# A click-through tower with 39 lookup tables: the calls of the same operations in another order

### What does this kernel compute?

```python
e = jnp.stack([tbl_f[ids[:, f]] for f in range(39)], axis=1)   # 2048 x 39 x 64, float32
s = jnp.sum(e, axis=-1)
z = s[:, _ROW] * s[:, _COL]                                    # 741 pairs
h = jnp.concatenate([z, dense_ctx], axis=1)                    # 757
h = jnp.maximum(h @ W_top1 + b_top1, 0.0)                      # 512
h = jnp.maximum(h @ W_top2 + b_top2, 0.0)                      # 256
y = h @ W_top3
```

### Which lines change?

The lists of SyncE, VectorE, ScalarE and TensorE are written in another order. No function is changed, and none is called more or less often; GpSimd's list stays. On VectorE the first row sum, `sum_a(0, 0)`, comes first, and `sum_piece(1, 2)` and `split_middle(1)` ahead of `masks(1)` and the picks of chunk 1. The staging loads keep their order among themselves. The diff is long; shown are the first part of each list, and the same kind of exchange goes on through chunks 2 and 3.

```diff
--- before.py
+++ after.py
@@ -347,58 +347,58 @@
                 a, b = PIECES[q]
                 to_stage(GROUPS + i * len(PIECES) + q, (b - a) * DIM, mid_tables[i][:, a * DIM:b * DIM])
 
+            load_select()
             load_w1(0)
-            load_group(0)
-            load_select()
-            load_group(1)
+            for n in range(2):
+                load_group(n)
             load_w1(1)
-            for n in range(2, 5):
-                load_group(n)
-            save_shelves()
-            for n in range(5, 7):
+            for n in range(2, 7):
                 load_group(n)
             load_w1(2)
             load_piece(0, 0)
-            load_shelves(1, 0)
+            save_shelves()
             load_piece(0, 1)
+            for n in range(2):
+                load_shelves(1, n)
             load_mid_shelves(0)
-            for n in range(1, 3):
+            load_w1(3)
+            load_piece(0, 2)
+            load_piece(1, 0)
+            load_w1(4)
+            load_piece(1, 1)
+            load_shelves(1, 2)
+            load_w1(5)
+            save_slots()
+            load_mid_shelves(1)
+            for n in range(3, 5):
                 load_shelves(1, n)
-            load_piece(0, 2)
-            load_w1(3)
-            for n in range(2):
-                load_piece(1, n)
-            load_w1(4)
-            load_shelves(1, 3)
-            save_slots()
-            load_shelves(1, 4)
-            load_w1(5)
+            load_piece(1, 2)
             load_shelves(1, 5)
+            load_w2()
+            load_shelves(1, 6)
             load_slots(1)
-            load_shelves(1, 6)
-            load_w2()
-            load_mid_shelves(1)
-            load_piece(1, 2)
-            load_piece(2, 0)
+            for n in range(2):
+                load_piece(2, n)
             load_shelves(2, 0)
-            load_piece(2, 1)
-            load_shelves(2, 1)
...
                                          in1=h1_hi[:, m, cs].bitcast(F32), op0=ALU.max, op1=ALU.subtract
                                          ).then_inc(h1_lo_ready, 1)
 
+            sum_a(0, 0)
+            onehots(0, 0)
             middle_slots()
-            for n in range(2):
-                onehots(0, n)
-            split_w1(0)
-            for n in range(2, 6):
+            for n in range(1, 4):
                 onehots(0, n)
             split_groups(0)
-            sum_a(0, 0)
+            onehots(0, 4)
             masks(0)
-            split_w1(1)
-            pick(0, 0)
+            onehots(0, 5)
+            for n in range(2):
+                split_w1(n)
             onehots(0, 6)
             split_groups(1)
             sum_a(0, 1)
+            pick(0, 0)
             split_w1(2)
-            onehots(1, 0)
             pick(0, 1)
             sum_piece(0, 1)
-            for n in range(2):
-                multiply(0, n)
+            onehots(1, 0)
+            multiply(0, 0)
+            onehots(1, 1)
             mid_onehots(0)
             remainder(0, 0)
-            for n in range(1, 3):
-                onehots(1, n)
+            multiply(0, 1)
+            sum_a(0, 2)
+            split_w1(3)
+            sum_piece(0, 2)
+            split_middle(0)
+            remainder(0, 1)
             multiply(0, 2)
-            remainder(0, 1)
-            sum_piece(0, 2)
-            sum_a(0, 2)
-            split_middle(0)
+            pick_middle(0, 0)
             remainder(0, 2)
-            split_w1(3)
-            pick_middle(0, 0)
             sum_a(0, 3)
             split_a(0)
             sum_piece(1, 1)
             multiply(0, 3)
+            onehots(1, 2)
+            remainder(0, 3)
+            split_w1(4)
             onehots(1, 3)
-            remainder(0, 3)
+            split_w1(5)
             multiply(0, 4)
+            mid_onehots(1)
             onehots(1, 4)
-            split_w1(4)
-            onehots(1, 5)
-            split_w1(5)
             remainder(0, 4)
             sum_b(0)
             split_b(0)
+            sum_piece(1, 2)
+            multiply(0, 5)
+            for n in range(5, 7):
+                onehots(1, n)
+            remainder(0, 5)
+            split_middle(1)
+            split_w2()
             masks(1)
-            onehots(1, 6)
-            pick(1, 0)
-            multiply(0, 5)
-            split_w2()
-            remainder(0, 5)
-            mid_onehots(1)
-            pick(1, 1)
+            remainder_h(0, 0)
+            for n in range(2):
+                pick(1, n)
+            pick_middle(1, 0)
+            for n in range(1, 4):
+                remainder_h(0, n)
+            pick_middle(1, 1)
+            multiply(1, 0)
+            sum_piece(2, 1)
+            remainder(1, 0)
             sum_a(1, 0)
-            remainder_h(0, 0)
-            sum_piece(1, 2)
-            for n in range(1, 3):
-                remainder_h(0, n)
-            for n in range(2):
-                multiply(1, n)
-            remainder_h(0, 3)
+            multiply(1, 1)
+            sum_piece(2, 2)
+            remainder(1, 1)
+            for n in range(2):
+                onehots(2, n)
             sum_a(1, 1)
-            remainder(1, 0)
-            pick_middle(1, 0)
-            split_middle(1)
-            sum_piece(2, 1)
-            onehots(2, 0)
-            pick_middle(1, 1)
-            remainder(1, 1)
-            onehots(2, 1)
...
                 act.dma_start(out[:, c * CHUNK:(c + 1) * CHUNK].rearrange("o (q n) -> (o q) n", n=P),
                               y_sb[0:3 * LANE + 1:LANE, :]).then_inc(y_out, 16)
 
-            for n in range(17):
+            for n in range(13):
                 copy_shelf(n)
             round_w1(0)
-            for n in range(17, 28):
+            for n in range(13, 28):
                 copy_shelf(n)
-            round_w1(1)
-            for n in range(2):
+            for n in range(3):
                 copy_slots(n)
             copy_sums(0)
-            for n in range(2, 7):
+            for n in range(3, 7):
                 copy_slots(n)
-            for n in range(3):
+            copy_look(0, 0)
+            round_w1(1)
+            for n in range(1, 3):
                 copy_look(0, n)
             round_w1(2)
-            copy_look(0, 3)
             copy_sums(1)
-            copy_look(0, 4)
+            for n in range(3, 5):
+                copy_look(0, n)
             sum_piece(0, 0, 0)
             for n in range(5, 7):
                 copy_look(0, n)
             sum_piece(0, 0, 1)
             place_early(0)
             place_factor(0, 0)
-            copy_look(1, 0)
-            for n in range(2):
-                round_z(0, n)
+            round_z(0, 0)
+            round_w1(3)
             for n in range(2, 4):
                 sum_piece(0, 0, n)
+            copy_look(1, 0)
+            round_z(0, 1)
+            sum_piece(1, 0, 0)
             round_z(0, 2)
-            round_w1(3)
+            sum_piece(1, 0, 1)
+            round_w1(4)
...
                 if half != 0:
                     mm.then_inc(y_acc, 1)
 
-            for n in range(11):
+            for n in range(10):
                 spread(n)
             sum_group(0)
-            for n in range(11, 16):
+            for n in range(10, 14):
                 spread(n)
             sum_group(1)
-            for n in range(16, 20):
+            for n in range(14, 21):
                 spread(n)
             sum_group(2)
-            for n in range(20, 25):
+            for n in range(21, 25):
                 spread(n)
             sum_group(3)
             for n in range(25, 28):
                 spread(n)
-            spread_slots(0)
+            for n in range(3):
+                spread_slots(n)
             sum_group(4)
-            for n in range(1, 5):
+            for n in range(3, 6):
                 spread_slots(n)
             turn_sums(0)
-            for n in range(5, 7):
-                spread_slots(n)
+            spread_slots(6)
             sum_group(5)
-            for n in range(4):
+            for n in range(3):
                 lookup(0, n)
             sum_group(6)
-            lookup(0, 4)
+            for n in range(3, 5):
+                lookup(0, n)
             turn_sums(1)
-            sum_lanes(0, 0)
             for n in range(5, 7):
                 lookup(0, n)
+            for n in range(2):
+                sum_lanes(0, n)
+            select_first(0, 0)
+            for n in range(2):
+                select_second(0, n)
+            for n in range(4):
+                layer1(0, 0, n)
             lookup(1, 0)
-            sum_lanes(0, 1)
-            select_first(0, 0)
-            for n in range(3):
-                select_second(0, n)
-            for n in range(2):
-                layer1(0, 0, n)
-            lookup(1, 1)
-            for n in range(2, 4):
-                layer1(0, 0, n)
+            select_second(0, 2)
+            lookup_middle(0, 0)
             for n in range(3):
```

(338 more changed lines are left out.)

39 lines of the change are left out of this document (12 added, 27 removed).

### What does the profiler show before the change?

One profiled execution on the slowest core, in us unless ns is written; L12 is line 12 of the kernel. 1 busy time (PEld: TensorE's weight loads), 2 busy tenths in 40 slices (PEclk: granted clock), 3 DMA queues, 4 the chain that ended last, 5 costly groups with the idle time before them and its releaser, 6 DMA issues. The chain is left out here.

```text
span 280.6 us, 3228 instructions
## 1 busy us (share of the span) xinstructions
PE 173.0 (62%) x962; PEld 96.9 (35%) x962; DVE 140.2 (50%) x323; ACT 124.0 (44%) x474; POOL 125.7 (45%) x130
## 2 busy tenths in 40 slices
PE   1934000410013019669579977678869999999996
PEld 0100000000000004226335554444447655777583
DVE  3202100000000005599668859997959989976540
ACT  2723000200002025789466755734686766642442
POOL 6777777777777203471745756066720000000000
PEclk9997555555555555858956999999999999999999
DMA  7997116211151000996999999777698900000000
GB/s 241 360 395 242 26 28 221 56 23 28 28 173 28 14 0 13 291 407 207 316 230 367 396 389 267 185 276 298 145 353 301 377 1 5 3 3 0 0 2 0
DMA packets 14145, 47.00 MB, mean 167 GB/s; under 512 B 3756, under 2 KB 4780, under 8 KB 11312
## 3 DMA queue, kind: packets, MB, share of 16 engines
q1 hardware_dynamic: 9480, 42.47, 43.7%
q0 software_dynamic: 3968, 4.07, 6.4%
q10 hardware_dynamic: 680, 0.25, 0.4%
HBM read 46.53 MB, written 0.25 MB: 167 GB/s over the span
## 5 line engine op out<-in xcount | busy, mean ns | idle before, releaser
L413 POOL DMA_INDIRECT rows<-tab,idc x124 | 124.2, 1002 | 79.5 <-DVE a_sum L520 36.6
L1268 PE MATMUL ph<-z_hi,w_hi 128*128 128x512 f32 (+2 forms) x96 | 45.6, 475 | 0.7 <-issue 0.7
L799 ACT CAST shelf_b<-ph 128x512 bf16<-128x512 f32 x28 | 15.1, 611 | 69.2 <-remote 46.7
L1272 PE MATMUL ph<-z_lo,w_hi 128*128 128x512 f32 (+2 forms) x96 | 39.3, 409 | 0.0
L1269 PE MATMUL ph<-z_hi,w_lo 128*128 128x512 f32 (+2 forms) x96 | 39.2, 409 | 0.0
L889 ACT ACTIVATE stage<-stage 128x64 f32<-128x64 f32 x160 | 38.5, 246 | 0.0
L1239 PE MATMUL ph<-ids_h,bc 128*128 128x512 bf16 x28 | 12.8, 523 | 41.1 <-issue 17.8
L480 DVE TENSOR_SCALAR shelf_b<-shelf_b,fc 128x2048 bf16<-128x2048 bf16 x28 | 21.0, 758 | 32.8 <-issue 31.5
L889 ACT ACTIVATION_READ_ACCUMULATOR stage<-stage 128x1 f32 x160 | 30.6, 191 | 0.0
L1248 PE MATMUL ph<-ids_h,bc 128*32 128x512 bf16 x28 | 4.1, 607 | 40.8 <-ACT shelf_b L799 23.2
L457 DVE CAST tparts<-pb 128x160 bf16<-128x160 f32 x1 | 0.3, 324 | 50.7 <-PE pb L1091 50.7
(11 more groups left out here) (103 smaller groups left out, 260.0 us busy)
## 6 DMA issues: line engine op xcount, KB each, us to landing
shelf_b<-shelf_scratch SPq DMA_DIRECT2D x22, 512.0 KB
stage<-shelves SPq DMA_DIRECT2D x10, 1024.0 KB
stage<-shelves SPq DMA_DIRECT2D x5, 1088.0 KB
stage<-group SPq DMA_DIRECT2D x5, 1024.0 KB
slot_b<-slot_scratch SPq DMA_DIRECT2D x12, 224.0 KB
stage<-group SPq DMA_DIRECT2D x2, 1280.0 KB
rows<-tab,idc POOLq DMA_INDIRECT x124, 7.8
w_raw<-w SPq DMA_DIRECT2D x6, 256.0 KB
```

What stands on the lines that cost most here:

```text
L413: pool.indirect_dma_start(rows[:, n % ROW_RING, k, :], None, late_tables[k], bass.IndirectOffsetOnAxis(ap=idc[:, at:at + 1], axis=0)).then ...
L799: act.copy(shelf_b[:, f, :], SPREAD_BANKS[f % 3][:, :]).then_inc(shelf_copied, 1)
L1268: pe.matmul(ph[m][:, cs], hi, z_hi[0:n, k % ZRING, cs], start=(k == 0), stop=False)
L1272: mm = pe.matmul(ph[m][:, cs], hi, z_lo[0:n, k % ZRING, cs], start=False, stop=(k == KCH - 1 and half != 0))
```

### What were the times without the change?

| | before |
|---|---|
| median of 3 executions | 285.7 us (282.72 to 287.68) |
| profiled execution: time, span | 282.44 us, 280.6 us |
| TensorE matmul busy | 173.0 us (62%) |
| VectorE busy | 140.2 us (50%) |
| ScalarE busy | 124.0 us (44%) |
| GpSimd busy | 125.7 us (45%) |
| mean granted TensorE clock | 0.811 |
| HBM | 46.53 MB read, mean 167 GB/s |

### What was predicted before the run?

The prediction took GpSimd's long run of gathers, holding TensorE back, to bound the front. It summed 285.7 + 6.2 + 1 - 5 = 288 us, with a range of 279 to 297 us.

### Faster or slower?

Change in run time: +3.9%.

| | before | after |
|---|---|---|
| median of 10 executions | 285.03 us (281.54 to 290.52) | 297.01 us (292.54 to 300.98) |
| profiled execution: time, span | 282.44 us, 280.6 us | 291.82 us, 290.0 us |
| mean granted TensorE clock | 0.811 | 0.788 |

The kernel after is slower by a factor of 1.0391, with a 95% interval of 1.0309 to 1.0472. The factors here leave disturbed executions out, so they need not be the quotient of two medians.

What follows compares the result with a forecast made beforehand.

Steps and rivals of the forecast that it cites:

- What bounds the front: Between 28 and 105 us: GpSimd's long run of 53 gathers, one every 1.25 us, was taken to hold TensorE back.
- The cost in the front, 6.2 + 1 us: Before the first transposed sums: five more gathers of tile 8 add 6.2 us, slot spreads put ahead about 1 us.
- That stretch can give back some 20 us at most; ... should recover a part, which I put at 5 us: Behind 105 us: reordered calls fill TensorE's idle time, mostly by fewer waits for products and one-hots, gaining 5 us.
- The rival of 281 us: The slow front ends when its own work is done, whatever the gathers do; only the gain behind it stands.
- The rival of 296 us: Front grows by 7 us; copies of looks and middle tables' sums collide on the lookup bank, chunks 1 and 2, 3 us.

### Why was the prediction right about the direction and short by 9 us?

The main cause of the slowdown is one call. VectorE's first row sum was moved to the head of its list, which let GpSimd pass its first wait: 77 indirect gathers in an unbroken run instead of 72, ending at 100.0 us instead of 93.7 us. The slow front (the time until TensorE turns the first group sums) ended with them, at 112.9 us instead of 105.4 us. With that call alone put back into the kernel after, the median fell from 297.0 to 290.1 us; with it alone moved ahead in the kernel before, it rose from 286.2 to 293.7 us. That is 7 to 7.5 us of the 12.0 us by the medians. The share is less sure than the direction: the second of these kernels is slower by a factor of 1.043 with an interval of 1.003 to 1.084, and between single profiled executions the two steps are 3.1 and 12.9 us. The front itself moved by 7.9 and 7.0 us.

- **What bounds the front: right.** The prediction took the long run of gathers for what holds TensorE back, and called it suggested and not proved. It is shown now: with no gathers the front takes 24 us instead of 105 us, and with gathers in batches of 8 and a pause of about 5 us behind each it takes 27 us. With pauses in all chunks the kernel before takes 255.4 us instead of 285.2 us, a factor of 0.902.
- **The cost in the front, 6.2 + 1 us: right in sum.** It measured 7.5 us in the profiles. Of the two terms, the first (five more gathers) is borne out, and the second, 1 us for slot spreads ahead of the fifth group sum, has no support: the kernel after with the row sum put back turns its sums at 104.97 us, no later than before. The five gathers carry all of it: the 6.3 us by which the run ends later, and the rest within the spread of when the stalls let go.
- **"That stretch can give back some 20 us at most; ... should recover a part, which I put at 5 us": wrong.** This step failed: the prediction let the calls reordered behind the front give back 5 us. Behind the front the kernel after lost 1.9 us in the profiles, and with the row sum put back the new order still cost 4.0 us by the medians (6.3 us between the profiled executions). The first chunk, from the turn to its output, did gain 4.0 us. The second lost 3.9 us (47.7 us from output to output instead of 43.8 us) and the third 1.7 us. I had read TensorE's idle time as room that another order would fill, with no row that said which wait the new order takes away.
- **The rival of 281 us,** a front that ends when its own work is done whatever the gathers do, is refuted by the 24 us and 27 us fronts above.
- **The rival of 296 us** came nearest to the time. It had the front grow by the whole 7 us, and copies of looks and the middle tables' sums collide on the single lookup bank in chunks 1 and 2 for 3 us more. The front did grow by 7.5 us, and chunks 1 and 2, counted from 0, lost 3.9 and 1.7 us, with waits in chunk 1 around that bank (lines below). That the collision made them is not shown, as they lie beside gathers.
- **The range** of 279 to 297 us has the 297.01 us at its very edge, and slower by over 2%, which came, had been given 0.32, less than the 0.45 for a change within 2%. 288 us was short by 9 us, of which the gain that did not come is 5 us and the loss of about 4 us in its place the rest.

In that chunk (the second) of the kernel after these waits stand in and just behind a run of 12 gathers from 175.4 to 190.6 us. All three are around the bank `look`:

```profile
188.18 0.59 ACT L835 CAST picked<-look 128x512 bf16<-128x512 f32 x1 [4.45 <-remote]
192.52 0.32 DVE L512 SCALAR_TENSOR_TENSOR mid_picked<-bc,mid_slot,look 128x98 f32<-128x98 bf16 x1 [5.83 <-remote]
194.15 0.59 ACT L835 CAST picked<-look 128x512 bf16<-128x512 f32 x1 [5.38 <-PE look L1110]
```

I took long runs of gathers for the rest of the loss too, and that did not hold: with pauses in all chunks of both kernels, and no run over 10 gathers, the new order was still 4.7 us slower (260.1 against 255.4 us). Its gathers also ended 5.8 us later there, and the loss lay in the stretch before the third output, which came 1.8 to 1.9 us after the last gather in both. Which of the two causes the other stays open.

### What carries over to other kernels?

Where several engines stand idle together in front of waits that name no releaser, look at what runs without a break beside them; here it was GpSimd's gathers, and 15 added waits in its list made the kernel before a tenth faster. A call that only lets another engine run ahead is a change to that engine too: ask what the freed engine will do and what that costs the rest. A gap in the busiest engine is no gain until a row names the wait that the new order removes.

### What did the runs show of the hardware?

- In a long run of gathers, one each 1.25 us, the engines that wait for TensorE got its results at a pace of 2.6 to 2.8 us for each matmul record, at a granted clock of 0.5. Four small matmuls with one signal took 10.5 and 11.2 us. The delay was there from about 5 to 13 us into a run, and faded some 5 to 10 us after its end. In the kernel before, beside the two runs of 5 gathers (109.6 to 125.5 us) no wait of ScalarE for TensorE was over 1.9 us; its runs of 8 and 10 gathers showed waits of 2.7 to 4.0 us, though I had taken runs of 8 to be free of them. Not all of these need be of this kind, as ScalarE waits 4.3 us for TensorE at 276.4 us too, long after the last gather. Behind a run of 10 in the kernel before with the row sum first there was one of 10.6 us. In runs of 40 and more, in this and the other kernels, there were waits of 15 to 41 us.
- The data did not pile up: from 46 to 60 us of the kernel after, inside the long run, the DMA engines moved 26 GB/s, which is one gather of 128 rows of 256 bytes in 1.25 us, at a busy share of 0.13.
- The Trainium skill, "DMA: Bandwidth & Descriptors", section Latency and other measured facts, offers contention for the ports of the software queue's descriptor rings as a guess at why two of the DMA engines are usually slower. No run here shows that, or a path that the gathers and TensorE's matmuls share; what delays them is unexplained.
